# Transposing matmuls for the head sums, more work on GpSimd, four weight units ahead, and x and the first projection weights on one queue

## What was changed

The head sums are given as transposes (`is_transpose=True`), with the same operands. A step `keep_warm` of 10 matmuls of 128x512 is put between the second head sum and the first output projection. Products 2 and 6, difference 7, the low halves of the second projection weights and those of the first two turned sums go from VectorE to GpSimd. For the low halves ScalarE writes an fp32 copy beside the fp16 one, since GpSimd reads them from SBUF. Four units are dequantised before the first turn in place of five. x and the first half of the projection weights are loaded in turn by SyncE's queue; ScalarE's queue loads nothing. The steps of all engines are put in a new order.

```diff
         def _(sp):
-            def load_weights(k):
-                sp.dma_start(wraw[:, 1, k, :], wqkv_d[1, k]).then_inc(wraw_loaded[1][k], 16)
+            def load_weights(c, k):
+                sp.dma_start(wraw[:, c, k, :], wqkv_d[c, k]).then_inc(wraw_loaded[c][k], 16)
 
             for k in range(KT):
                 sp.dma_start(xs[:, k, :], xblk[:, k * TB:(k + 1) * TB]).then_inc(x_loaded[k], 16)
+                load_weights(0, k)
...
             load_unit(0)
             for k in range(KT):
-                load_weights(k)
+                load_weights(1, k)
+            load_unit(1)
             sp.dma_start(bv, bv_d.partition_broadcast(P)).then_inc(biases_loaded, 16)
             sp.dma_start(bo, bo_d.partition_broadcast(P)).then_inc(biases_loaded, 16)
             sp.dma_start(rows, x_rows.rearrange("t p n -> p t n")).then_inc(rows_loaded, 16)
             sp.dma_start(WO[:, :], wo_d).then_inc(wo_loaded, 16)
-            for u in range(1, ALL_UNITS):
+            for u in range(2, ALL_UNITS):
                 load_unit(u)
             for rt in range(TT):
...
+            def weights_low(k):
+                pool.wait_ge(wqkv_hi, KT + k + 1)
+                nc.gpsimd.tensor_tensor(wqkv[:, 1, 1, k, :], wraw[:, 1, k, :], wqkv[:, 1, 0, k, :],
+                                        ALU.subtract).then_inc(wqkv_lo_pool, 1)
...
-                pool.wait_ge(pool_angles_ready, 1)
+                pool.wait_ge(pool_angles_ready, POOL_DIFFERENCES.index(u) + 1)
+                ge(pool, dif_used, u - 3)
...
+            def second_weights_high(k):
+                act.wait_ge(wraw_loaded[1][k], 16)
+                nc.scalar.activation(wraw[:, 1, k, :], wraw[:, 1, k, :], ACT.Copy, scale=W_SCALE).then_inc(wraw_scaled, 1)
+                act.wait_ge(wraw_scaled, k + 1)
+                nc.scalar.activation(wqkv[:, 1, 0, k, :], wraw[:, 1, k, :], ACT.Copy).then_inc(wqkv_hi, 1)
...
-                nc.scalar.activation(ot[:, rt % 2, 0, :], row_bank[rt], ACT.Copy, scale=O_SCALE).then_inc(ot_hi, 1)
-                if rt >= TT // 2:
-                    nc.scalar.activation(ot32[:, rt % 2, :], row_bank[rt], ACT.Copy, scale=O_SCALE).then_inc(ot_kept, 1)
+                nc.scalar.activation(ot[:, rt % 2, 0, :], row_bank[rt], ACT.Copy, scale=O_SCALE)
+                nc.scalar.activation(ot32[:, rt % 2, :], row_bank[rt], ACT.Copy, scale=O_SCALE).then_inc(ot_kept, 1)
...
-                    own.tick(nc.vector.scalar_tensor_tensor(mine, turns, ROUND, mine, ALU.subtract, ALU.subtract))
+                    in_bank = UNITS - 1 - TT
+                    by_tile = [v.rearrange("p (t n) -> p t n", t=count) for v in (turns, mine)]
+                    own.tick(nc.vector.scalar_tensor_tensor(by_tile[1][:, :in_bank], by_tile[0][:, :in_bank], ROUND,
+                                                            by_tile[1][:, :in_bank], ALU.subtract, ALU.subtract))
+                    dve.wait_ge(dif_ready_pool, 1)
+                    nc.vector.scalar_tensor_tensor(pool_queries, by_tile[0][:, in_bank], ROUND, by_tile[1][:, in_bank],
+                                                   ALU.subtract, ALU.subtract).then_inc(pool_angles_ready, 1)
...
-                            start=(g == 0), stop=(g == KV_HEADS - 1))
+                            start=(g == 0), stop=(g == KV_HEADS - 1), is_transpose=True)
                 last.then_inc(sum_ready, 1)
+
+            def keep_warm(_):
+                pe.wait_ge(wo_hi, 1)
+                pe.wait_ge(dif_ready, differences_by_vector(UNITS))
+                for _ in range(WARM_UPS):
+                    nc.tensor.matmul(bank[4], wo_halves[:, 0, 0, 0:P], wo_halves[:, 0, 1, :], start=True, stop=True)
 
             def project_o(rt):
                 if rt == 0:
                     pe.wait_ge(wo_lo, 1)
-                if rt < TT // 2:
-                    pe.wait_ge(ot_lo, rt + 1)
-                else:
-                    pe.wait_ge(ot_kept, rt - TT // 2 + 1)
+                pe.wait_ge(ot_kept, rt + 1)
                 for a, h in HALVES:
-                    if a == 1 and rt >= TT // 2:
-                        pe.wait_ge(ot_lo_pool, rt - TT // 2 + 1)
...
-POOL_TILES = (0, 1)
-POOL_UNITS = tuple(u for u in range(UNITS) if u % TT in POOL_TILES)
-DVE_UNITS = tuple(u for u in range(UNITS) if u % TT not in POOL_TILES)
-
-
-POOL_DIFFERENCES = (3,)
-POOL_ORDER = [("dif", 3), ("product", 0), ("product", 1), ("product", 4), ("product", 5), ("rows_bias", 0), ("rows_bias", 1),
-              ("rows_bias", 2), ("rows_bias", 3), ("wo_low", 0), ("product", 8), ("product", 9), ("product", 12), ("product", 13), ("turned_low", 2), ("turned_low", 3)]
+POOL_UNITS = (0, 1, 2, 4, 5)
+DVE_UNITS = tuple(u for u in range(UNITS) if u not in POOL_UNITS)
+
+
+POOL_DIFFERENCES = (3, 7)
+POOL_ORDER = ([("rows_bias", rt) for rt in range(TT)] + [("dif", 3), ("product", 0), ("product", 1), ("product", 4), ("product", 5),
+              ("product", 2), ("product", 6), ("wo_low", 0), ("dif", 7), ("product", 8), ("turned_low", 0), ("product", 9),
+              ("turned_low", 1), ("product", 12), ("product", 13), ("turned_low", 2), ("turned_low", 3)])
 
 SCALAR_ORDER = ([("prepared", 0), ("narrow", 0), ("square", 0), ("square", 1), ("square", 2), ("square", 3),
                  ("root", 0)] + [("weights_high", k) for k in range(KT)] +
-                [("whi", 0), ("sine", 0), ("sine", 1), ("sine", 2), ("rescore", 0), ("sine", 3), ("rescore", 1),
-                 ("square", 4), ("square", 5), ("narrow", 1), ("root", 1)] + [("wo_split", k) for k in range(KT)] + [("sine", 4),
-                 ("sine", 5), ("rescore", 4), ("turned", 0), ("sine", 6), ("rescore", 5), ("sine", 7),
-                 ("turned", 1), ("narrow", 2), ("table", ACT.Sqrt), ("spread", 0), ("spread", 1), ("deviation", 0),
-                 ("x1", 0), ("x1", 1), ("whi", 1), ("turned", 2), ("keep_high", 0), ("keep_high", 1), ("narrow", 3), ("whi", 2),
-                 ("narrow", 4), ("turned", 3), ("whi", 3), ("whi", 4), ("spread", 2)])
+                [("whi", 0), ("narrow", 1), ("sine", 0), ("sine", 1), ("sine", 2), ("rescore", 0), ("sine", 3), ("rescore", 1),
+                 ("square", 4), ("square", 5), ("root", 1), ("rescore", 2), ("whi", 1)] + [("wo_split", k) for k in range(KT)] +
+                [("sine", 4), ("sine", 5), ("rescore", 4), ("turned", 0), ("sine", 6), ("rescore", 5), ("sine", 7),
+                 ("turned", 1), ("narrow", 2), ("table", ACT.Sqrt), ("spread", 0), ("narrow", 3), ("whi", 2), ("spread", 1),
+                 ("deviation", 0), ("x1", 0), ("x1", 1), ("turned", 2), ("turned", 3), ("keep_high", 0),
+                 ("keep_high", 1), ("whi", 3), ("spread", 2)])
 SCALAR_EARLY = {}
 SCALAR_MIDDLE = {0: [("spread", 3), ("deviation", 1)]}
 SCALAR_BETWEEN = {0: [("x1", 2), ("x1", 3)], 1: [("keep_high", 2), ("keep_high", 3)], LAST - 2: [("spread", 4), ("spread", 5)]}
 
 VECTOR_ORDER = ([("weights_low_0", k) for k in range(KT)] + [("prepare", 0), ("dq", 0)] +
-                [("rotate", k) for k in range(4)] + [("weights_low_1", k) for k in range(KT)] +
-                [("norm_inverse", 0), ("norm", 0), ("dif", 0), ("dif", 1), ("norm", 1), ("dif", 2), ("value", 0),
-                 ("scores", 0), ("scores", 1), ("value", 1), ("scores", 2), ("product", 2),
-                 ("rotate", 4), ("rotate", 5), ("scores", 3), ("product", 3),
-                 ("product", 6), ("product", 7), ("norm_inverse", 1),
-                 ("norm", 2), ("dif", 4), ("dif", 5), ("dif", 6), ("dif", 7), ("scores", 4), ("scores", 5),
-                 ("turned_low", 0), ("scores", 6), ("product", 10), ("scores", 7), ("turned_low", 1), ("product", 11), ("product", 14),
-                 ("product", 15), ("add", 0), ("add", 1), ("wlo", 0), ("ln", 0), ("dq", 1), ("dq", 2), ("wlo", 1), ("keep_low", 0),
-                 ("keep_low", 1), ("dq", 3), ("wlo", 2), ("dq", 4), ("add", 2), ("wlo", 3), ("add", 3), ("wlo", 4), ("ln", 1)])
+                [("rotate", k) for k in range(4)] +
+                [("dq", 1), ("norm_inverse", 0), ("norm", 0), ("dif", 0), ("dif", 1), ("norm", 1), ("dif", 2), ("value", 0),
+                 ("scores", 0), ("scores", 1), ("value", 1), ("scores", 2),
+                 ("rotate", 4), ("rotate", 5), ("scores", 3), ("product", 3), ("product", 7), ("norm_inverse", 1),
+                 ("norm", 2), ("dif", 4), ("dif", 5), ("dif", 6), ("scores", 4), ("scores", 5),
+                 ("scores", 6), ("product", 10), ("scores", 7), ("product", 11), ("product", 14),
+                 ("product", 15), ("wlo", 0), ("wlo", 1), ("add", 0), ("dq", 2), ("add", 1), ("ln", 0), ("dq", 3), ("wlo", 2),
+                 ("keep_low", 0), ("keep_low", 1), ("wlo", 3), ("add", 2), ("add", 3), ("ln", 1)])
...
-                 ("directions", 4), ("turn_norms", 1), ("sum", 0), ("sum", 1), ("project_o", 0), ("project_o", 1),
-                 ("sum", 2), ("turn_x1", 0), ("turn_x1", 1), ("sum", 3), ("project_o", 2), ("project_o", 3)])
```

(40 more changed lines are left out.)

## What the kernel has to compute

```python
def _softmax_kernel(x, R):
    n = jnp.sqrt(jnp.sum(x * x, axis=-1, keepdims=True))
    x = x / jnp.maximum(n, 1e-06)
    p = jnp.einsum('...d,ed->...e', x, R)
    return jnp.concatenate([jnp.sin(p), jnp.cos(p)], axis=-1) / math.sqrt(F)

# attention: hidden 512, 16 heads of 32, 8 key/value heads, rotary q and k
qp, kp = _softmax_kernel(q, R), _softmax_kernel(k, R)
kv = jnp.einsum('bhsf,bhsd->bsfd', kp, v)       # sums over heads, for each token
out = jnp.einsum('bhsf,bsfd->bhsd', qp, kv)
att = out.reshape(b, s, 512) @ Wo.T + bo
x = _layernorm(x + att)

# FFN: width 4096, weights dequantised from 4-bit codes and a scale per 32
gate, up = x @ Wg.T, x @ Wu.T
inter = (tanh(0.79788 * (gate + 0.044715 * gate ** 3)) * gate * 0.5 + gate * 0.5) * up
x = _layernorm(x + inter @ Wd.T)
```

## Baseline

| what | value |
|---|---|
| time, median of 2 runs | 384.42 us (350.4 and 418.44) |
| profiled execution, its own time | 352.99 us |
| its span, slowest core (7) | 351.1 us; the others 345.4 to 347.3 |
| mean granted TensorE clock, core 7 | 0.983; the others 0.989 to 0.998 |
| PE busy | 339.8 us (97%) |
| VectorE (DVE) busy | 309.9 us (88%) |
| ScalarE (ACT) busy | 191.8 us (55%) |
| GpSimd (POOL) busy | 34.0 us (10%) |
| PE's share of the chain that ended last | 74% |
| FFN matmuls L1058 and L1068 in that chain | 55% |
| head sums L1026 in that chain | 8% |

### Its profile

One profiled execution on the slowest core, in us unless ns is written; L12 is line 12 of the kernel. 1 busy time (PEld: TensorE's weight loads), 2 busy tenths in 40 slices (PEclk: granted clock), 3 DMA queues, 4 the chain that ended last, 5 costly groups with the idle time before them and its releaser, 6 DMA issues.

```text
span 351.1 us, 5266 instructions; the slowest of 8 cores (345.4 to 351.1 us)
## 1 busy us (share of the span) xinstructions
PE 339.8 (97%) x1890; PEld 193.6 (55%) x1890; DVE 309.9 (88%) x626; ACT 191.8 (55%) x306; POOL 34.0 (10%) x24
## 2 busy tenths in 40 slices
PE   6999999999999999999999999999999999999992
PEld 2459669789677444444444444444444444467770
DVE  1589789899979999999999999999999999997575
ACT  2384777935665654653644564464555454643355
POOL 1400595711100000000000000000000000000000
PEclk9996899999999999999999999999999999999998
DMA  6985000003203323223323323332433323310003
GB/s 170 281 281 168 1 33 2 0 2 119 91 30 109 104 88 121 88 93 121 119 72 109 119 67 116 119 108 73 119 120 99 111 92 119 114 39 2 0 2 119
DMA packets 17545, 32.86 MB, mean 94 GB/s; under 512 B 1904, under 2 KB 2288, under 8 KB 17392
## 3 DMA queue, kind: packets, MB, share of 16 engines
q1 hardware_dynamic: 16944, 31.48, 28.6%
q10 hardware_dynamic: 576, 1.05, 1.0%
HBM read 31.48 MB, written 1.05 MB: 93 GB/s over the span
## 4 chain that ended last, share of the span: by engine, by line
PE 74%; DVE 12%; issue 6%; DMA 3%; ACT 2%; SPq 1%; ACTq 0%
PE bank L1058 37%; PE bank L1068 18%; PE bank L1026 8%; DMA code_ring<-codes 3%; DVE weights L856 3%; PE bank L1007 3%; PE bank L1043 3%; PE bank L967 2%; DVE zone_b L626 2%; DVE zone_c L903 1%; DVE zone_d L873 1%; PE bank L947 1%; ACT zone_b L443 1%; DVE zone_c L894 1%; DVE fp_bits L849 1%
## 5 line engine op out<-in xcount | busy, mean ns | idle before, releaser
L1058 PE MATMUL bank<-x_transposed,zone_a 128*128 128x512 f16 (+1 forms) x384 | 65.0, 326 | 0.6 <-DVE zone_c L907 0.6
L1058 PE MATMUL bank<-x_transposed,weights 128*128 128x512 f16 (+1 forms) x360 | 64.6, 336 | 0.0
L856 DVE SCALAR_TENSOR_TENSOR weights<-fp_bits,scale_ring 128x1024 f32<-128x1024 fp8e5 x48 | 59.3, 1235 | 0.2
L1058 PEld LDWEIGHTS bank<-x_transposed,zone_a 128*128 128x128 f16 x384 | 37.4, 98 | 27.6 <-issue 1.5
L1058 PEld LDWEIGHTS bank<-x_transposed,weights 128*128 128x128 f16 x360 | 35.2, 98 | 28.1 <-issue 0.6
L514 ACT ACTIVATE zone_c<-bank 128x512 f32<-128x512 f32 (+1 forms) x39 | 20.0, 514 | 42.6 <-PE bank L1058 42.6
L1058 PE MATMUL bank<-x_transposed,zone_b 128*128 128x512 f16 x192 | 42.7, 379 | 0.0
L560 ACT ACTIVATE zone_d<-zone_c 128x512 f16<-128x512 f32 (+1 forms) x39 | 21.5, 550 | 36.1 <-DVE zone_c L907 36.1
L494 ACT ACTIVATE codes<-code_ring 128x512 uint8<-128x512 uint8 x48 | 29.8, 621 | 9.3 <-DVE weights L856 5.0
L1068 PE MATMUL bank<-zone_a,zone_d 128*128 128x512 f16 x144 | 33.5, 379 | 0.0
L1068 PE MATMUL bank<-weights,zone_d 128*128 128x512 f16 x144 | 33.5, 379 | 0.0
(11 more groups left out here) (115 smaller groups left out, 470.2 us busy)
## 6 DMA issues: line engine op xcount, KB each, us to landing
code_ring<-codes SPq DMA_DIRECT2D x48, 256.0 KB, 3.0
scale_ring<-scales SPq DMA_DIRECT2D x48, 256.0 KB, 2.7
zone_a<-wqkv ACTq DMA_DIRECT2D x4, 256.0 KB, 8.3
zone_a<-xblk SPq DMA_DIRECT2D x4, 256.0 KB, 8.0
zone_a<-wqkv SPq DMA_DIRECT2D x4, 256.0 KB, 12.1
rows<-x_rows SPq DMA_DIRECT2D x1, 1024.0 KB, 15.8
wo_rows<-wo SPq DMA_DIRECT2D x1, 1024.0 KB, 18.2
out<-rows SPq DMA_DIRECT2D x4, 256.0 KB, 2.1
```

The lines of the kernel that those rows point to most:

```text
L856: nc.vector.scalar_tensor_tensor(by_nibble(two(W32, u, UW)), by_nibble(two(BITS, u, UW).bitcast(F8)), FP4_BITS * FFN_SCALE, two(SCL, u, UC ...
L1058: last = nc.tensor.matmul(ps[:, lo:hi], hidden_weight(c, m, kt, a, nt), xt[:, h, kt, lo:hi], start=(kt == 0 and a + h == 0), stop=(kt == K ...
```

## On the chip

New time over old: 1.0585, so slower.

The changed kernel is slower. Its median is 373.62 us (368.67 to 387.57, 11 runs); the kernel before has 364.68 us over all its 10 runs, and 348.9 to 351.9 us in the four that are compared. The ratio is 1.0585, with a 95% interval of 1.0513 to 1.0656, or about 20 us.

A forecast was written before the change was run, and what follows sets the result against it. TensorE was taken to set the end, in the chain from 52.70 us and in the FFN. Cheaper sums, less warm matmuls and delays, start the FFN 6 us sooner: from 350.4 us to 344.5 us, range 340 to 350.

The forecast's parts named there:

- The FFN's length with one unit less ahead: In the FFN: it stays bound by TensorE, and its length was expected to hold with one unit less ahead.
- The sums' price: Head sums on TensorE: 128 sums at 119 ns each take 15.2 us instead of 28.8, so 13.6 us go.
- The ten warm matmuls: On TensorE: they add 2.2 us, at the 216 ns of an output projection's matmul.
- What of that reaches the FFN's start: Ahead of the FFN: not all of the sums' saving is kept; FFN starts near 87 us, a gain of 6 us.
- the work at the start: At the kernel's start: the first loads, and also the moved low halves, were thought to lie in slack.
- the projection forecast to end near 71 us: Second output projection: ends near 71 us, 1.5 us earlier, as copies wait for ScalarE and low halves for GpSimd.
- The norm behind dequantisation: Ahead of the FFN: norm and x1's transpose, behind two dequantisations on VectorE, give back 2 to 3 of 7 us.
- The clock as the way to lose: Ahead of the FFN: TensorE's idle gap and transposes lower the clock, GpSimd delays the second sum: 353 us; slower 0.06.
- The chances: Whole kernel: faster by over 2% 0.42, within 2% 0.52, slower 0.06.

## Afterwards

### Why the prediction was wrong

Forecast: 344.5 us, a gain of 6 us. Measured: 1.0585 times the kernel before, about 20 us slower.

**The FFN's length with one unit less ahead.** The forecast took it as unchanged. This is the step that failed, and the main cause of the measured outcome: from its first matmul to the end the FFN took 268.8 to 272.2 us on the eight cores where it had taken 258.4 to 258.9. That is 10 to 14 us by core, of about 20. One unit less ahead, put alone into the kernel before, made that stretch 270.1 and 270.3 us on the two cores at the full clock. Five units put back into the changed kernel made it 258.8 and 259.5 us. The mechanism shows at two places. A plan gives each turn of the FFN the next units to dequantise. With four ahead every unit comes one place later, so the second down weights of chunk 0 (unit 5) are scaled in the fourth turn and their low half is made in the fifth, where TensorE already wants it; it waits 4.0 us. And the 32nd turn, a half one, gets two units where it had one. On the changed kernel's slowest core, core 5, VectorE was at the second unit from 328.6 us, its product of gate and up came behind that at 334.6 us, and TensorE waited 3.8 us for it. Behind the first wait 24 matmuls took 4.2 to 4.4 us on every core in place of 2.78 us, and behind the second up to 5.28 us, as the granted clock had fallen towards the lower of its two levels, 1.2 GHz. Against the slowest core before, core 5 was 2 us late when the FFN began, 9 us late after the half turns of chunk 0, and 15.7 us late at the end. A mean busy share of 88% for VectorE hid this. In the kernel before it was 96% between 128 and 320 us, with units in every turn, and 63% in the last 31 us, when no units were left: there was little slack in which VectorE could catch up.

**The sums' price.** The forecast read 119 ns for a transpose from x1's, against 226 ns for a plain fp32 matmul of the same size, and 13.6 us off TensorE. Right: 64 transposing sums took 7.2 us, 113 ns each, and all of them 14.4 us where they had taken 28.8. The ten warm matmuls took 2.3 us, with 2.2 us forecast; no run left them out, so what they gave is open.

**What of that reaches the FFN's start.** The forecast was 87 us, 6 us sooner than 92.79 us. Measured 91.0 to 95.1 us. Two things failed here. First, 92.79 us was the slowest core's (core 7 of the kernel before), which had a stretch at a granted clock of 0.57 between 30 and 40 us; the other seven started at 86.8 to 88.8 us. So a dip of one core had been read as the kernel's own price, and a start at 87 us would have gained nothing on the others. Second, the forecast called the work at the start slack and left unit 1's dequantisation ahead of the first angles out of the sum. On core 5 it kept VectorE from the first norms until 35.5 us (24.1 to 25.2 us once it was moved back): 4.9 us of idle time for ScalarE's conversion of the codes, then 6.4 us of work, in which GpSimd's additions held four decode instructions for 1.0 to 1.3 us each in place of 0.22. ScalarE's sines came late, the squares behind them in ScalarE's list too, and TensorE stood still for 6.6 to 8.6 us ahead of the second norm sums and went on at a lower clock: its next four matmuls took 3.57 us, not 1.88. So the first two sums began at 57.1 us on core 5, not at 52.7, and the projection forecast to end near 71 us ended at 74.4. With GpSimd's additions put later, that wait was 3.9 and 4.4 us on the two cores that tell, but TensorE then waited 3.4 us for GpSimd in the output projection and nothing was gained. With unit 1's dequantisation moved back, and five units ahead, the wait was 0.2 to 2.7 us, the FFN started at 84.0 to 88.5 us, and the kernel took 353.1 and 353.6 us beside 349.6 to 351.0 us for the kernel before.

**The norm behind dequantisation.** The forecast charged 2 to 3 us for the norm and x1's transpose behind two dequantisations on VectorE. The wait ahead of that transpose was 4.5 us on all eight cores, and the 24 matmuls of the projection behind it took 7.04 us on core 5, with 5.34 us before. With five units ahead, unit 1 moved back and the norm put first, the wait vanished and the FFN started at 79.6 to 84.1 us, but a wait of 4.95 us came up ahead of the next transpose, inside the FFN, and the spans stayed at 345.2 to 350.4 us. So on cores at the full clock even the repaired kernel ends where the old one does. VectorE had no idle time there from 60.3 us until the second norm ended at 88.3 us (core 4), so its list comes last, and shorter sums take nothing off it.

**The clock as the way to lose.** The forecast named it, with an idle gap of TensorE between 62 and 68 us and a time of 353 us. The clock did fall, but at other places and behind waits: on core 5 it was 0.69 between 40 and 49 us, 0.82 and 0.70 between 81 and 95 us, and 1.00 between 57 and 81 us, where the gap had been expected. With five units put back it was 1.00 again in both places of the FFN, with all the transposes in place.

**The chances.** 6% for slower was far too low: one unit less ahead moved every later unit by one place, and that stood in the sum as nothing.

### What to carry to other kernels

Where a pipeline's plan is shifted by one place, check each end of it, turn by turn, for what is needed when and what each turn has time for; a mean busy share over stages with and without that work hides how full the engine is in each. Work taken off one engine comes through only until the next engine's list is in the way: follow that list, from its first item, to the point where both are needed. And look at the chain on several cores before a start time is read as the kernel's own.

### What the runs showed of the hardware

GpSimd can hold VectorE for whole instructions. A 16-bit tensor_scalar from SBUF to SBUF took 1.30 us beside GpSimd's additions of 1.24 us and 0.22 us without; two fp32 to fp16 subtractions with both inputs in SBUF took 3.27 us at 75.65 us beside a GpSimd product, where one alone takes 1.22 us. The Trainium skill, "SBUF — State Buffer", section "Who interferes with whom", says that the two engines share a pair of ports, that GpSimd and a VectorE instruction in a two-port mode, which tensor_scalar can enter, block each other, the second to come for the other's whole instruction, and that a VectorE instruction with two SBUF inputs contends with GpSimd's reads. Both observations agree. Each of the eight cores of the changed kernel had such a stretch near 28 to 36 us, some in the decode and some in the angles.

A run of transposes alone need not bring the granted clock down. With five units ahead and unit 1's dequantisation moved back, TensorE on core 0 did transposing sums only from 49.2 to 56.3 us:

```profile
48.00:52.00 4.00, 2.89 (x27) 2.88 (x27) 3.86 (x8) 3.06 (x4) 4.00 (x3) 1.00 0.00 0
52.00:56.00 4.00, 4.00 (x39) 4.00 (x38) 3.57 (x4) 3.78 (x4) 4.00 (x2) 1.00 0.00 0
56.00:60.00 4.00, 4.00 (x22) 1.83 (x19) 1.68 (x2) 3.97 (x8) 4.00 (x3) 1.00 0.00 0
```

The Trainium skill, "TensorE: Matmul & The Clock Gate", section "Part 4: PE-mode transpose", says that transposes do not count as busy for the clock in the same way; here 7.2 us of them, behind a gap of 1.1 us, left the granted clock at 1.00, and it was 1.00 in the projection behind them too. No run here shows more than 64 of them in a row.

Long stretches at a granted clock of 0.81 made the largest differences between runs: 376.51 against 350.39 us, medians of the same kernel before on two chips. On core 5 of the kernel before with the transposing sums alone:

```profile
70.00:80.00 10.00, 9.50 (x65) 7.98 (x63) 9.72 (x26) 8.15 (x15) 1.16 (x1) 0.81 0.37 104
80.00:90.00 10.00, 10.00 (x61) 6.44 (x60) 9.79 (x19) 4.17 (x8) 1.15 (x1) 0.81 0.25 81
```

The Trainium skill, "TensorE: Matmul & The Clock Gate", section "Seeing it yourself", says that a peak-current limiter takes a whole die to 13/16 of the clock once a third core on it does dense matmuls. 13/16 is 0.81, as in these rows; but the kernel before ran 346 us at 0.98 and more with all eight cores in dense matmuls, so here the limiter did not always act. Nor did it take whole dies: with four units ahead in the kernel before, cores 4 and 5 had 0.81 between 60 and 120 us and cores 6 and 7, of the same die, 0.97. Where most cores had that clock, the transposing sums alone gained about 2%, which the two cores at the full clock did not show.
